# Token-choice layers rebuilt: routing and experts as one stage, the shared expert first, split weights kept for the second layer

## The chip, the cores and the metric

The kernel runs on the eight cores of one Trainium2 chip. Every core works on its own 4 of the 32 batch entries and the cores exchange nothing. The metric is the device time of the slowest core in microseconds (us).

## What is computed

The input is 32 sequences of 256 tokens of width 128. Six layers follow one another, each on the layernorm of x and added to x:

```python
x = x + 0.5 * expert_choice_ffn0(layernorm(x))   # stage a
x = x + attention0(layernorm(x))                 # stage b
x = x + 0.5 * expert_choice_ffn0(layernorm(x))   # stage c
x = x + 0.5 * token_choice_ffn1(layernorm(x))    # stage d
x = x + attention1_and_mlp(layernorm(x))         # stage e
x = x + 0.5 * token_choice_ffn1(layernorm(x))    # stage f

def token_choice_ffn1(x):      # shared_up (1,128,512), routed_up (8,128,512), *_down (...,512,128)
    probs = softmax(x @ router_w)                # 8 experts
    gates = probs where expert is in the top 2, else 0
    return gelu(x @ shared_up) @ shared_down + x \
         + sum(gates[..., e:e+1] * (gelu(x @ routed_up[e]) @ routed_down[e]) for e in range(8))
```

The change concerns stages d and f, which use the same weights. Every expert is computed for all tokens there, and the gate is applied to its hidden values.

## The kernel before

**Engines and order.** The program is written per engine: each stage is a block with one instruction list for TensorE, ScalarE, VectorE, GpSimd and SyncE, ordered by semaphores. Each engine takes its list strictly in order. A stage ends with a barrier of all engines, and `Names.close` clears the stage's semaphores and adds a barrier.

**Precision.** Expert matmuls run on fp32r operands. To keep accuracy each operand is split into a rounded part (`hi`) and a rest (`lo = value - hi`), and `three` (L427) issues three matmuls: hi*hi, lo weight*hi, hi weight*lo.

**Stages d and f before** are two blocks each. `normalise_and_route` (tags `dr`, `fr`) takes layernorm statistics of all 8 token tiles (VectorE L147 to L158, one power on GpSimd per half, L164), normalises them (L201), transposes them on TensorE (L224), stores `xT` and `xh` (ScalarE L240, L242), multiplies by the router weights (L229) and stores the logits (L245). VectorE meanwhile adds half of xn to x (L206) and makes `xl` (L210). ScalarE and GpSimd split the first two experts' weights there (`split_rounded` L415, `split_rest` L424). `experts` (tags `de`, `fe`) comes after a barrier. It has NE = 9 experts, the eight routed ones first and the shared one last with a constant gate of 0.5; each expert has two units of 512 tokens, so there are 18 units. For unit m:

- TensorE: `up(m)`, 12 matmuls into `ps_h` in two halves; `spread_gates(m)`, one matmul that spreads a row of gates (L520); `down(m-2)`, 12 matmuls into `ps_y`, which accumulates over all experts. Before the first gate, `turn_gates` transposes the gates (L509).
- ScalarE: `gelu(m)` in two halves (L558), `round_h(m-1)` in two halves (L565).
- VectorE: `rest_of_h(m-1)` in two halves (L600), `apply_gate(m)` in two halves (L595). Ahead of the loop it works out softmax, the top two and the gates (`top2_gates`).
- GpSimd: from expert 2 on, both parts of the weight split (L417, L424), in three rotating buffers, each waiting until the `down` of the expert three before has freed its buffer.
- SyncE: `load_expert` (L406, L407), two transfers of 256 KB per expert, into two raw buffers.

In stage d, SyncE also issues 20 transfers for the layer-1 attention and MLP (`loads`, L476) after the loads of expert 3 and ahead of those of expert 4. Among them are `c_aug` (83 rows of 4 KB) and `c_rows` (83 rows of 1 KB). GpSimd prepares tables from them (`prepare_layer1`) after expert 4's split.

Attention stages begin with `keep_warm` (L107), 8 matmuls whose result isn't used, and have two more at several steps.

## Time and profile before

| | us |
|---|---|
| median of 3 runs (lowest, highest) | 712.2 (711.08, 713.27) |
| the profiled execution's own time | 712.69 |
| its span, first to last instruction of its slowest core (core 2) | 710.9 |
| spans of the 8 cores | 701.8 to 710.9 |
| stage d, first statistics to the end of the last `down` | 291.2 to 423.0 |
| stage f, the same | 571.5 to 703.6 |
| TensorE, VectorE, ScalarE, GpSimd busy, share of the span | 79%, 74%, 51%, 28% |

Busy shares are averages over stages with different limits. Start times are in us from the first instruction of the span. A matmul row's duration runs to its modelled end, so back-to-back matmuls overlap in the rows, and their pace is the distance between starts.

### The profile page before, as it was taken

To read this page: it belongs to the slowest core of one execution; us is meant where nothing else is said; L and a number is where in the kernel's file an instruction comes from. 1 tells how busy PE (TensorE), PEld (TensorE's weight loads), DVE (VectorE), ACT (ScalarE), POOL (GpSimd) and SP (SyncE) were. 2 spreads that over 40 slices of the span, in tenths; PEclk is the share of its full clock that TensorE was granted. 3 is DMA by queue.
4 is the path that set the end of the run, shared out by engine and by line. 5 is a ranking of instruction groups with operands and counts; after the bars stand their busy time and mean duration, and the time that the engine had idled before them with its cause. 6 is when DMAs were issued, how large, how long until landed. Compare 5 with 4: busy or idle time off the path is not lost. (4 is left out here: it accounts for less than half of the span.)

```text
span 710.9 us, 10199 instructions; the slowest of 8 cores (701.8 to 710.9 us)
## 1 busy us (share of the span) xinstructions
PE 565.2 (79%) x3504; PEld 459.4 (65%) x3504; DVE 526.7 (74%) x1135; ACT 366.0 (51%) x558; POOL 202.4 (28%) x164
## 2 busy tenths in 40 slices
PE   2049977999950799298999987899996739899996
PEld 2039965777630699276777765788874626677774
DVE  3794867677637478669999967766748778999984
ACT  2335723666620465356666642566652325765663
POOL 3663634010011056322572205000004332233310
PEclk9998978999975689679999999999997958999999
DMA  5600000110000000252211000010100023112001
GB/s 168 157 22 2 2 0 16 30 30 21 13 0 0 1 1 2 59 128 61 61 31 31 0 1 12 22 29 23 24 2 0 1 59 90 30 31 59 1 1 30
DMA packets 29177, 22.26 MB, mean 31 GB/s; under 512 B 3807, under 2 KB 25331, under 8 KB 29126
## 3 DMA queue, kind: packets, MB, share of 16 engines
q1 hardware_dynamic: 29126, 21.61, 11.8%
q8 instruction: 29, 0.48, 0.3%
q14 instruction: 22, 0.18, 0.1%
HBM read 17.41 MB, written 0.52 MB: 25 GB/s over the span
## 5 line engine op out<-in xcount | busy, mean ns | idle before, releaser
L729 DVE CUSTOM_DVE_ANT_0 ec_sums<-ec_ps_s,k_within 128x256 f32<-128x256 f32 x128 | 48.2, 421 | 21.9 <-PE ec_ps_s L857 21.8
L600 DVE TENSOR_TENSOR fe_hl<-fe_h,fe_hh 128x1024 fp32r<-128x1024 f32 x36 | 55.7, 1589 | 7.7 <-ACT fe_hh L565 7.3
L600 DVE TENSOR_TENSOR de_hl<-de_h,de_hh 128x1024 fp32r<-128x1024 f32 x36 | 55.6, 1586 | 7.8 <-ACT de_hh L565 7.5
L723 DVE TENSOR_REDUCE b_mx<-b_ps_s 128x2 f32<-128x512 f32 x64 | 43.2, 688 | 20.4 <-PE b_ps_s L857 20.3
L565 ACT ACTIVATE fe_hh<-fe_h 128x1024 fp32r<-128x1024 f32 x36 | 37.2, 1057 | 36.6 <-DVE fe_h L595 22.8
L565 ACT ACTIVATE de_hh<-de_h 128x1024 fp32r<-128x1024 f32 x36 | 37.1, 1056 | 36.7 <-DVE de_h L595 19.7
L1018 ACT ACTIVATE ec_pT<-ec_ps_t 128x512 f32<-128x512 f32 x64 | 38.1, 598 | 29.2 <-PE ec_ps_t L879 28.0
L1018 ACT ACTIVATE b_pT<-b_ps_t 128x512 f32<-128x512 f32 x64 | 37.8, 596 | 21.6 <-PE b_ps_t L870 20.9
L595 DVE TENSOR_TENSOR fe_h<-fe_h,fe_ps_g 128x1024 f32<-128x1024 f32 x36 | 42.2, 1212 | 1.9 <-PE fe_ps_g L520 1.9
L595 DVE TENSOR_TENSOR de_h<-de_h,de_ps_g 128x1024 f32<-128x1024 f32 x36 | 42.2, 1212 | 1.9 <-PE de_ps_g L520 1.9
L870 PE MATMUL b_ps_t<-b_qm,b_kz 128*128 128x256 f32 x128 | 36.4, 320 | 3.3 <-DVE b_qm L737 2.0
L870 PE MATMUL ec_ps_t<-ec_qm,ec_kz 128*128 128x256 f32 x128 | 35.9, 312 | 1.3 <-DVE ec_qm L737 0.9
L558 ACT ACTIVATE de_h<-de_ps_h 128x1024 f32<-128x1024 f32 x36 | 34.8, 1012 | 3.1 <-PE de_ps_h L432 3.1
L857 PE MATMUL b_ps_s<-b_kz,b_qs 128*128 128x256 f32 x128 | 33.2, 293 | 3.9 <-DMA b_kz<-b_ks 2.9
L558 ACT ACTIVATE fe_h<-fe_ps_h 128x1024 f32<-128x1024 f32 x36 | 34.8, 1012 | 2.8 <-PE fe_ps_h L432 2.8
L857 PE MATMUL ec_ps_s<-ec_kz,ec_qs 128*128 128x256 f32 x128 | 32.4, 286 | 2.7 <-DMA ec_kz<-ec_ks 1.5
L1332 POOL TENSOR_SCALAR ce_spread<-k_time,ce_tg_sum 65x256 fp32r<-65x256 f32 x16 | 20.4, 1289 | 43.9 <-DVE ce_tg_sum L1376 31.4
L430 PE MATMUL fe_ps_h<-f_xh,f_wh 128*128 128x512 f32 x72 | 29.4, 408 | 3.3 <-ACT fe_h L558 2.3
L430 PE MATMUL de_ps_h<-d_xh,d_wh 128*128 128x512 f32 x72 | 29.4, 408 | 3.2 <-ACT de_h L558 2.3
L870 PEld LDWEIGHTS b_ps_t<-b_qm,b_kz 128*128 128x128 f32 x128 | 23.5, 191 | 12.9 <-ACT b_pT L1018 6.6
L430 PE MATMUL de_ps_y<-de_hh,d_wh 128*128 128x512 f32 x72 | 29.8, 414 | 0.0
L430 PE MATMUL fe_ps_y<-fe_hh,f_wh 128*128 128x512 f32 x72 | 29.8, 414 | 0.0
(513 smaller groups left out, 1788.5 us busy)
## 6 DMA issues: line engine op xcount, KB each, us to landing
w_raw<-in_L_ffn_w SPq DMA_DIRECT2D x16, 256.0 KB, 3.5
d_raw<-in_L_ffn_routed_up SPq DMA_DIRECT2D x8, 256.0 KB, 3.0
d_raw<-in_L_ffn_routed_down SPq DMA_DIRECT2D x8, 256.0 KB, 3.9
f_raw<-in_L_ffn_routed_up SPq DMA_DIRECT2D x8, 256.0 KB, 2.8
f_raw<-in_L_ffn_routed_down SPq DMA_DIRECT2D x8, 256.0 KB, 3.4
b_kz<-b_ks SPq DMA_DIRECT2D x28, 64.0 KB, 2.0
ec_kz<-ec_ks SPq DMA_DIRECT2D x28, 64.0 KB, 2.1
k_va<-in_c_sel SPq DMA_DIRECT2D x2, 512.0 KB
```

The costliest lines, as they stand in the source:

```text
L430: pe.matmul(out, wa[cols], ma, start=first, stop=False)
L558: act.activation(h[m % 2][:, HALVES[half], :], ps_h[:, HALVES[half], :], ACT.Gelu).then_inc(s_gelu[half], 1)
L565: act.activation(hh[m % 2][:, HALVES[half], :], h[m % 2][:, HALVES[half], :], ACT.Copy).then_inc(s_hi[half], 1)
L595: dve.tensor_tensor(part, part, ps_g[:, m % 2, :].unsqueeze(1).to_broadcast([P, FC // 2, UW]), ALU.mult).then_inc(s_gated[half], 1)
L600: dve.tensor_tensor(hl[m % 2][:, HALVES[half], :], h[m % 2][:, HALVES[half], :], hh[m % 2][:, HALVES[half], :].bitcast(F32), ALU.subtract) ...
L723: ins = dve.tensor_reduce(mx[:, u, :], ps_s[:, head % 2, :, :], AX.X, ALU.max)
L729: ins = dve.tensor_tensor_reduce(sums[:, head % 2, c, :], ps_s[:, head % 2, c, :], dist["within"][:, c, :], 1.0, LOWEST, ALU.add, ALU.max, ...
L857: ins = pe.matmul(ps_s[:, head % 2, c, :], qs[n % 2][:, g, c * P:(c + 1) * P], kz[n % 3][:, g, h, :], start=True, stop=True)
L870: ins = pe.matmul(ps_t[:, head % 2, c, :], kz[n % 3][:, g, h, c * P:(c + 1) * P], qm[n % 2][:, g, :], start=c == 0 or dist is None, stop=d ...
L1018: act.activation(pT[:, head % (QUADS * HG), :, :], ps_t[:, head % 2, :, :], ACT.Exp, scale=SM_SCALE).then_inc(sem["probs"], 1)
L1332: ins = eng.tensor_scalar(spread[:, e % RING, b, :], T["time"][:, :], tg_sum[:, 0, k:k + 1], None, ALU.is_equal)
```

## The change

`token_choice` replaces `token_choice_ffn` and `experts`, in stages d and f.

- Routing and experts are one block, with no barrier between them. Layernorm runs in two halves of four tiles each. TensorE starts with 8 `keep_warm` matmuls, has 2 between the two transposes and 1 between the two router products.
- The shared expert comes first (units 0 and 1). It needs no gate: its factor 0.5 is in the scale of `round_h` and `rest_of_h`. Gates are turned and spread from unit 2 on. `gelu` and `round_h` keep one order throughout. Adding half of xn to x moves behind unit 3's gate.
- All nine experts' split weights stay in SBUF (`stack_hi`, `stack_lo`). Stage d makes them; stage f loads and splits none. In stage d ScalarE rounds them (`round_weights(k)`, behind `gelu` of the even units m = 2(k-2)) and VectorE takes the rest (`rest_of_weights(k)`, behind the gate of the odd units m = 2k-3); k = 1 is done ahead of the loop. The shared expert's weights are split by GpSimd in stage b (`split_shared`, at its step 6).
- Raw weights of the shared expert and expert 1 are loaded in stage a, once that stage's own weights are split. SyncE loads stacks 2 to 8 in stage d, stack k when stack k-2 is split; the 20 layer-1 transfers stay behind stack 3 and ahead of stack 4.
- GpSimd in stage d has the two powers, one small add and `prepare_layer1` left.
- In SBUF, one of three `va` buffers goes (it wasn't read), `oT` of the expert-choice stage shares memory with `h`, two raw buffers are lent to stage a.

```diff
+def load_stack(sp, S, k):
+    if k >= 2:
+        sp.wait_ge(S["s_wl"], k - 1)
+    raw, done = S["raw"][k % 2], S["s_raw"][k % 2]
+    sp.dma_start(raw[:, 0, :], S["weights"][k][0]).then_inc(done, 16)
+    sp.dma_start(raw[:, 1, :].rearrange("p (c d) -> p c d", c=FC), S["weights"][k][1]).then_inc(done, 16)
+def token_choice(nc, tag, T, router, S, first_time, pool_late=None, loads=()):
+    NU, SHARED = NE * UNITS, UNITS
...
+            if first_time:
+                for k in range(2, NE):
+                    load_stack(sp, S, k)
+                    if k == 3:
+                        for dst, src, done in loads:
+                            sp.dma_start(dst, src).then_inc(done, 16)
         @block.gpsimd
         def _(pool):
-            pool.tensor_tensor(both[:, :], ident[0:2 * NE, 0:NE], ident[0:2 * NE, NE:2 * NE], ALU.add).then_inc(s_both, 1)
-            for e in range(AHEAD, NE):
-                if e >= SPLIT_BUFS:
-                    pool.wait_ge(s_down, (e - SPLIT_BUFS + 1) * UNITS)
-                split_rounded(pool, B, e)
-                split_rest(pool, B, e)
-                if e in pool_after:
-                    pool_after[e](pool)
+            for u in range(UNITS):
+                layernorm_rstd(pool, T, tmp, s_var, s_rstd, tiles(u), u)
+            pool.tensor_tensor(both[:, :], ident[0:2 * E, 0:E], ident[0:2 * E, E:2 * E], ALU.add).then_inc(s_both, 1)
+            if pool_late:
+                pool_late(pool)
...
+            def turn_x(u):
+                pe.wait_ge(s_xn, u + 1)
+                for k in range(UT):
+                    ins = pe.transpose(ps_g[:, u, k * P:(k + 1) * P], xn[:, u * UT + k, :], ident[:, :])
+                ins.then_inc(s_tp, 1)
+            def route(u):
+                pe.wait_ge(s_xT, u + 1)
+                for k in range(UT):
+                    ins = pe.matmul(ps_y[:, u, k * E:(k + 1) * E], xT[:, u, k * P:(k + 1) * P], router[:, :], start=True, stop=True)
+                ins.then_inc(s_lg, 1)
             def up(m):
-                if i == 0:
-                    pe.wait_ge(s_wl, e + 1)
+                if first_time and i == 0:
+                    pe.wait_ge(S["s_wl"], e + 1)
+                if m < UNITS:
+                    pe.wait_ge(s_xh, m + 1)
+                    pe.wait_ge(s_xl, m + 1)
...
-                if m >= 2:
-                    pe.wait_ge(s_gated[1], m - 1)
+                if m >= SHARED + 2:
+                    pe.wait_ge(s_gated[1], m - SHARED - 1)
                 else:
                     pe.wait_ge(s_both, 1)
-                    pe.wait_ge(s_gT, m + 1)
-                pe.matmul(ps_g[:, m % 2, :], both[:, e:e + 1].to_broadcast([2 * NE, P]), gT[:, i, :], start=True, stop=True).then_inc(s_spread, 1)
+                    pe.wait_ge(s_gT, i + 1)
+                pe.matmul(ps_g[:, m % 2, :], both[:, e - 1:e].to_broadcast([2 * E, P]), gT[:, i, :], start=True, stop=True).then_inc(s_spread, 1)
...
+            keep_warm(pe, T, ps_h[:, 0, :], 8)
+            turn_x(0)
+            keep_warm(pe, T, ps_h[:, 0, :], 2)
+            turn_x(1)
+            route(0)
+            keep_warm(pe, T, ps_h[:, 0, :], 1)
+            route(1)
             for m in range(NU + 2):
                 if m < NU:
                     up(m)
-                if m == 1:
+                if m == SHARED:
                     turn_gates()
-                    spread_gates(0)
-                if 1 <= m < NU:
+                if SHARED <= m < NU:
                     spread_gates(m)
                 if m >= 2:
                     down(m - 2)
...
+            def round_weights(k):
+                act.wait_ge(S["s_raw"][k % 2], 32 * (k // 2 + 1))
+                act.activation(wh[k][:, :, :], S["raw"][k % 2][:, :, :], ACT.Copy).then_inc(S["s_wh"], 1)
...
-                    act.wait_ge(s_gated[half], m + 1)
-                    act.activation(hh[m % 2][:, HALVES[half], :], h[m % 2][:, HALVES[half], :], ACT.Copy).then_inc(s_hi[half], 1)
+                    if m < SHARED:
+                        act.wait_ge(s_gelu[half], m + 1)
+                    else:
+                        act.wait_ge(s_gated[half], m - SHARED + 1)
+                    act.activation(hh[m % 2][:, HALVES[half], :], h[m % 2][:, HALVES[half], :], ACT.Copy,
+                                   scale=0.5 if m < SHARED else 1.0).then_inc(s_hi[half], 1)
+            act.activation(warm[:, :], ident[:, 0:1], ACT.Exp)
+            if first_time:
+                round_weights(1)
+            for u in range(UNITS):
+                act.wait_ge(s_tp, u + 1)
+                act.activation(xT[:, u, :], ps_g[:, u, :], ACT.Copy).then_inc(s_xT, 1)
+                act.activation(xh[:, u * UW:(u + 1) * UW], ps_g[:, u, :], ACT.Copy).then_inc(s_xh, 1)
+            for u in range(UNITS):
+                act.wait_ge(s_lg, u + 1)
+                act.activation(T["logits"][:, u * UT:(u + 1) * UT, :],
+                               ps_y[:, u, 0:UT * E].rearrange("p (t e) -> p t e", e=E), ACT.Copy).then_inc(s_lgc, 1)
+            act.wait_ge(s_in, 1)
+            act.activation(T["logits"][:, :, :], T["logits"][:, :, :], ACT.Exp).then_inc(s_out, 1)
             for m in range(NU + 1):
-                if m == 1:
-                    gelu(1)
+                if m >= 1:
+                    round_h(m - 1)
+                if m < NU:
+                    gelu(m)
+                if m == SHARED:
                     for i in range(UNITS):
                         act.wait_ge(s_turn, i + 1)
-                        act.activation(gT[:, i, :], ps_g[0:2 * NE, i, :], ACT.Copy).then_inc(s_gT, 1)
-                if m >= 1:
-                    round_h(m - 1)
-                if m < NU and m != 1:
-                    gelu(m)
+                        act.activation(gT[:, i, :], ps_g[0:2 * E, i, :], ACT.Copy).then_inc(s_gT, 1)
+                if first_time and m % 2 == 0 and m // 2 + 2 < NE:
+                    round_weights(m // 2 + 2)
...
+            def rest_of_weights(k, parts):
+                dve.wait_ge(S["s_wh"], k + 1)
+                ins = dve.tensor_tensor(wl[k][:, parts, :], S["raw"][k % 2][:, parts, :], wh[k][:, parts, :].bitcast(F32), ALU.subtract)
+                if parts.stop == 2:
+                    ins.then_inc(S["s_wl"], 1)
...
+                    dst, src, rounded = (t[m % 2][:, HALVES[half], :] for t in (hl, h, hh))
+                    if m < SHARED:
+                        dve.scalar_tensor_tensor(dst, src, 0.5, rounded.bitcast(F32), ALU.mult, ALU.subtract).then_inc(s_lo[half], 1)
+                    else:
+                        dve.tensor_tensor(dst, src, rounded.bitcast(F32), ALU.subtract).then_inc(s_lo[half], 1)
+            for u in range(UNITS):
+                layernorm_stats(dve, T, st, tmp, s_stats, s_var, tiles(u), u)
+            for u in range(UNITS):
+                dve.wait_ge(s_rstd, u + 1)
+                for t in range(u * UT, (u + 1) * UT):
+                    ins = dve.tensor_scalar(xn[:, t, :], x[:, t, :], mean[:, t:t + 1], rstd[:, t:t + 1], ALU.subtract, ALU.mult)
+                ins.then_inc(s_xn, 1)
+            if first_time:
+                rest_of_weights(1, slice(0, 1))
+            for u in range(UNITS):
+                dve.wait_ge(s_xh, u + 1)
+                dve.tensor_tensor(xl[:, cols], ps_g[:, u, :], xh[:, cols].bitcast(F32), ALU.subtract).then_inc(s_xl, 1)
+            dve.wait_ge(s_lgc, UNITS)
+            top2_gates(dve, chain, (s_in, s_out), nc, T, n, gates[:, :, :])
+            if first_time:
+                rest_of_weights(1, slice(1, 2))
             for m in range(NU + 1):
                 if m >= 1:
                     rest_of_h(m - 1)
-                if m < NU:
+                if SHARED <= m < NU:
                     apply_gate(m)
+                if first_time and m % 2 == 1 and m // 2 + 2 < NE:
+                    rest_of_weights(m // 2 + 2, slice(0, 2))
+                if m == SHARED + 1:
+                    dve.wait_ge(s_xn, UNITS)
+                    dve.scalar_tensor_tensor(x[:, :, :], xn[:, :, :], 0.5, x[:, :, :], ALU.mult, ALU.add)
...
+                if beside and s == 6:
+                    beside(pool)
...
+            if loads:
+                sp.wait_ge(W["buffers"]["s_wl"], E)
+            for dst, src, done in loads:
+                sp.dma_start(dst, src).then_inc(done, 16)
...
+        def split_shared(pool):
+            pool.wait_ge(S["s_raw"][0], 32)
+            raw, hi, lo = S["raw"][0], S["wh"][0], S["wl"][0]
+            pool.tensor_copy(hi[:, :, :], raw[:, :, :]).then_inc(S["s_wh"], 1)
+            pool.wait_ge(S["s_wh"], 1)
+            for part in range(2):
+                for cols in (slice(0, F // 2), slice(F // 2, F)):
+                    ins = pool.tensor_tensor(lo[:, part, cols], raw[:, part, cols], hi[:, part, cols].bitcast(F32), ALU.subtract)
+            ins.then_inc(S["s_wl"], 1)
...
...
-        token_choice_ffn(nc, "d", T, router1, expert_weights, {4: prepare_layer1}, [(*pair, s_l1) for pair in layer1_loads])
+        token_choice(nc, "d", T, router1, S, True, prepare_layer1, [(*pair, s_l1) for pair in layer1_loads])
...
-        token_choice_ffn(nc, "f", T, router1, expert_weights)
+        token_choice(nc, "f", T, router1, S, False)
```

## Rows read from the trace of the kernel before

**Rows 1.** Windows of stage f: length, busy us (instructions), then clock, DMA share, GB/s.
```profile
610.00:630.00 20.00, 20.00 (x83) 15.24 (x84) 18.99 (x14) 13.65 (x15) 8.92 (x4) 1.00 0.09 26
```

The five pairs are PE, PEld, DVE, ACT and POOL in all window rows.

**Rows 2.** Timeline of TensorE, one unit of stage f (start, us, engine, line, operation).
```profile
640.39 0.50 PE L430 MATMUL fe_ps_y<-fe_hh,f_wh 128*128 128x512 f32 x1
...
643.25 0.39 PE L430 MATMUL fe_ps_h<-f_xh,f_wh 128*128 128x512 f32 x1
...
645.74 0.39 PE L432 MATMUL fe_ps_h<-f_xl,f_wh 128*128 128x512 f32 x1
...
646.49 0.50 PE L430 MATMUL fe_ps_y<-fe_hh,f_wh 128*128 128x512 f32 x1
```

**Rows 3.** Instructions on tile fe_h: line, count, ns min/median/max, first and last start.
```profile
L558 ACT ACTIVATE fe_h<-fe_ps_h x36: 1002/1010/1027, 590.0 to 695.0; 128x1024 f32<-128x1024 f32 x36
...
L565 ACT ACTIVATE fe_hh<-fe_h x36: 1044/1061/1065, 598.8 to 699.3; 128x1024 fp32r<-128x1024 f32 x36
L600 DVE TENSOR_TENSOR fe_hl<-fe_h,fe_hh x36: 1217/1226/3422, 599.9 to 700.5; 128x1024 fp32r<-128x1024 f32 x36
```

**Rows 4.** Timeline, stage f from its entry to the last down.
```profile
571.54 1.65 DVE L147 BATCH_NORM_STATS2 fr_st<-k_x 128x6 f32<-128x128 f32 x8 [1.00 <-PEq L140]
...
574.19 2.02 POOL L164 TENSOR_TENSOR k_rstd<-fr_tmp,k_neg_half 128x4 f32<-128x4 f32 x2 [5.83 <-DVE fr_tmp L158]
...
575.31 6.33 DVE L201 TENSOR_SCALAR f_xn<-k_x,k_mean,k_rstd 128x128 f32<-128x128 f32 x8 [1.20 <-POOL k_rstd L164]
576.29 2.35 POOL L424 TENSOR_TENSOR f_wl<-f_raw,f_wh 128x1024 fp32r<-128x1024 f32 x1
...
582.61 3.42 PE L229 MATMUL fr_ps_l<-k_router,fr_xT 128*128 128x8 f32 x16
...
587.84 1.28 ACT L558 ACT_TABLE_LOAD   x1
...
601.28 0.50 PE L430 MATMUL fe_ps_y<-fe_hh,f_wh 128*128 128x512 f32 x1
...
606.56 0.50 PE L430 MATMUL fe_ps_h<-f_xh,f_wh 128*128 128x512 f32 x1 [2.26 <-ACT fe_h L558]
...
703.33 0.39 PE L432 MATMUL fe_ps_y<-fe_hl,f_wh 128*128 128x512 f32 x1
```

**Rows 5.** Timeline, stage d: entry, two links of the gate chain, first down.
```profile
291.20 1.65 DVE L147 BATCH_NORM_STATS2 dr_st<-k_x 128x6 f32<-128x128 f32 x8 [1.16 <-PEq L140]
...
307.36 0.22 DVE L256 TENSOR_REDUCE de_red<-d_logits 128x8 f32<-128x64 f32 x1 [0.32 <-ACT d_logits L551]
...
311.19 0.98 DVE L277 TENSOR_SCALAR de_key<-de_left 128x64 f32<-128x64 f32 x1
...
320.70 0.50 PE L430 MATMUL de_ps_y<-de_hh,d_wh 128*128 128x512 f32 x1
```

**Rows 6.** Timeline, the same normalising in stage c, which splits no weights.
```profile
207.34 2.14 DVE L201 TENSOR_SCALAR c_xn<-k_x,k_mean,k_rstd 128x128 f32<-128x128 f32 x8 [1.23 <-POOL k_rstd L164]
```

**Rows 7.** Windows at attention entries: core 2 (stages b, e), then core 0 (b).
```profile
106.00:108.00 2.00, 0.99 (x3) 0.27 (x2) 1.85 (x3) 0.00 (x0) 1.80 (x2) 0.74 0.00 0
432.00:434.00 2.00, 2.00 (x6) 1.52 (x5) 1.05 (x9) 0.58 (x2) 0.77 (x1) 0.50 0.00 0
...
106.00:108.00 2.00, 1.95 (x7) 1.52 (x7) 1.90 (x13) 0.38 (x1) 0.00 (x0) 0.50 0.00 0
```

**Rows 8.** SyncE's issues in stage d: loads of expert 3, layer-1 transfers, expert 4.
```profile
307.33 0.50 SPq L406 DMA_DIRECT2D d_raw<-in_L_ffn_routed_up  x1
...
315.77 0.29 SPq L476 DMA_DIRECT2D k_rawaug<-in_c_aug  x1
...
333.01 0.81 SPq L406 DMA_DIRECT2D d_raw<-in_L_ffn_routed_up  x1
```

**Rows 9.** Two windows of stage d: length, clock, DMA share, GB/s.
```profile
322.00:324.00 2.00, 1.00 0.06 27
...
334.00:336.00 2.00, 1.00 0.92 172
```

More of the change, by code:

```diff
@@ L383, in _, with weight_buffers @@
                                         rows[:, g, c, :].rearrange("p (b e) -> p b e", e=E))
-def weight_buffers(n, raw, split, by_act):
-    return {"raw": [n.sb(f"raw{b}", [P, 2, F]) for b in range(raw)],
+def weight_buffers(n, raw, split, by_act, lent):
+    return {"raw": lent + [n.sb(f"raw{b}", [P, 2, F]) for b in range(len(lent), raw)],
             "wh": [n.sb(f"wh{b}", [P, 2, F], F32R) for b in range(split)],
@@ L464, in experts, with tiles @@
         block = ctx.enter_context(nc.Block())
-        def unit(m):
-            return m // UNITS, m % UNITS
+        def tiles(u):
+            return slice(u * UT, (u + 1) * UT)
         @block.sync
         def _(sp):
-            for e in range(AHEAD, NE):
-                load_expert(sp, B, weights, e)
-                if e == 2 * AHEAD - 1:
-                    for dst, src, done in loads:
-                        sp.dma_start(dst, src).then_inc(done, 16)
+            if first_time:
[4 more added lines that the diff above has]
+                            sp.dma_start(dst, src).then_inc(done, 16)
@@ L1275, in _, with chosen_ffn @@
                         second(u - 1)
[L1278 removed]
+def chosen_ffn(nc, tag, T, W, split_here, pool_first=None, loads=()):
     x, ident, slots, gates = T["x"], T["ident"], T["slots"], T["gates"]
@@ L1545, in _, with expert_choice_ffn @@
                 act.activation(oT[:, k * 512:(k + 1) * 512], ps_o[:, k, :], ACT.Copy).then_inc(s_oT, 1)
-def expert_choice_ffn(nc, tag, T, W, ahead, pool_experts=None, loads=()):
+def expert_choice_ffn(nc, tag, T, W, ahead, pool_experts=None, loads=(), late_loads=()):
     with ExitStack() as ctx:
@@ L1553, in expert_choice_ffn @@
                  xn=n.sb("xn", [P, TILES, D]), xn_hi=n.sb("xn_hi", [P, TILES, D], F32R), xn_lo=n.sb("xn_lo", [P, TILES, D], F32R))
[L1554 removed]
+        normalise_and_route(nc, tag + "r", T, W["router"], ahead=ahead, loads=loads)
         gates_expert_choice(nc, tag + "g", T, ahead)
[L1556 to L1568 removed]
+        chosen_ffn(nc, tag + "e", T, W, ahead["gathering"], pool_experts, late_loads)
 def program(nc, A, out):
@@ L1595, in program @@
         down = "(c f) d -> f c d"
-        expert_weights = [(A["L1_ffn_routed_up"][e], A["L1_ffn_routed_down"][e].rearrange(down, f=P)) for e in range(E)] + [
-            (A["L1_ffn_shared_up"][0], A["L1_ffn_shared_down"][0].rearrange(down, f=P))]
+        S = {"weights": [(A["L1_ffn_shared_up"][0], A["L1_ffn_shared_down"][0].rearrange(down, f=P))] + [
+                 (A["L1_ffn_routed_up"][e], A["L1_ffn_routed_down"][e].rearrange(down, f=P)) for e in range(E)],
+             "raw": [n.sb(f"rawstack{b}", [P, 2, F]) for b in range(2)], "wh": [n.sb("stack_hi0", [P, 2, F], F32R)], "wl": [n.sb("stack_lo0", [P, 2, F], F32R)],
+             "s_raw": [n.sem(f"stack_in{b}") for b in range(2)], "s_wh": n.sem("stack_hi"), "s_wl": n.sem("stack_lo")}
         start_loads = [(T["x"][:, :, :], A["L0_attn_x"].rearrange("b (c p) d -> p (b c) d", p=P)), (T["ident"][:, :], A["c_ident"]),
@@ L1617, in prepare_layer0 @@
             zero_attention(pool)
+        first_stacks = [(dst, src, S["s_raw"][k]) for k in range(2) for dst, src in
+                        ((S["raw"][k][:, 0, :], S["weights"][k][0]), (S["raw"][k][:, 1, :].rearrange("p (c d) -> p c d", c=FC), S["weights"][k][1]))]
         with ExitStack() as c:
             m = Names(nc, c, "w0")
-            W0 = {"b1": m.sb("b1", [P, E, FC]), "b2": m.sb("b2", [P, E]), "router": router0, "buffers": weight_buffers(m, 3, E, E)}
+            W0 = {"b1": m.sb("b1", [P, E, FC]), "b2": m.sb("b2", [P, E]), "router": router0, "buffers": weight_buffers(m, 3, E, E, S["raw"])}
             layer0_weights = [(A["L0_ffn_w1"][e], A["L0_ffn_w2"][e].rearrange(down, f=P)) for e in range(E)]
@@ L1642, in program @@
                             for r, g, c in ((2, E - 2, E), (0, 0, 0)))
-            expert_choice_ffn(nc, "a", T, W0, first, prepare_layer0, [(*pair, s_l0) for pair in layer0_loads])
-            attention(nc, "b", T, attn0, None, T["x"], True)
+            expert_choice_ffn(nc, "a", T, W0, first, prepare_layer0, [(*pair, s_l0) for pair in layer0_loads], first_stacks)
+            attention(nc, "b", T, attn0, None, T["x"], True, split_shared)
             expert_choice_ffn(nc, "c", T, W0, later)
+        S["wh"] += [n.sb(f"stack_hi{k}", [P, 2, F], F32R) for k in range(1, E + 1)]
+        S["wl"] += [n.sb(f"stack_lo{k}", [P, 2, F], F32R) for k in range(1, E + 1)]
         mlp = {"o": n.sb("wo", [P, D]), "up": n.sb("w1", [P, F]), "down": n.sb("w2", [P, FC, D]), "b1": n.sb("bf1", [P, FC])}
```

96 lines of the change are left out of this document (40 added, 56 removed).

## The prediction

> **What bounds the kernel now.** I read the list of cores first: core 2 is the slowest (710.9 us of span) and has only its own work, so one core's trace is enough, with one caution on the clock below. Then the page's slices showed where stages d and f lie, and windows of 20 us inside them showed one engine without a gap: TensorE is busy 20.00 of 20.00 us at full clock, VectorE 18.99, ScalarE 13.65 [rows 1]. VectorE's share looks close to a bound, so I asked what it consists of. Its rest_of_h has a median of 1.23 us and a longest of 3.42 [rows 3], and the long ones stand where GpSimd's weight splits run beside them. TensorE doesn't wait for it. The timeline of one unit gives TensorE's own pace: from one down's start to the next 646.49 - 640.39 = 6.10 us; an up of 12 matmuls takes 645.74 - 643.25 + 0.23 = 2.72 (0.2264 apart), say 2.73 with the small steps, so 24 matmuls are 5.46 and a gate spread with its seams costs 0.64 [rows 2]. Nothing in the change lowers the number of expert matmuls. What can be won is outside this pace: the entry of each stage, before and around the first units.
>
> The entries are long. In stage f, 29.8 us pass from the first statistics to the start of down(0) (571.5 to 601.3), and in stage d 29.5 (291.2 to 320.7) [rows 4, 5]. From there to the end of the last down are 703.56 - 601.28 = 102.3 us, the same in stage d. The work in it is 18 downs and 15 ups at 2.73 and 15 spreads at 0.64, together 99.7. The missing 2.6 is nearly one gap: TensorE stands 2.26 us ahead of up(3), for gelu(2), which ScalarE reaches late behind gated units [rows 4].
>
> **Stage f, with t = 0 at its first statistics.** I lay the new lists out, engine by engine.
>
> Statistics in halves: 4 x 0.21 and a chain of 0.9, so the first half's variance is there at 1.8 and the second's at 3.5. GpSimd takes 1.0 per power [rows 4]: 2.9 and 4.6. Normalising: before, 8 tiles took 6.33 us beside GpSimd's split [rows 4] and 2.14 in stage c without it [rows 6]. The split is gone, so 4 x 0.27 per half: ready at 4.7 and 5.8. The residual add, 1.2 on VectorE, is out of the entry.
>
> TensorE's clock decides the next part. In stage b the same 8 keep_warm matmuls start at half clock, and the clock rises during or right behind them: 0.74 over the window in which they end on core 2. Core 0 stayed at 0.50 there [rows 7]; it is the one of the 8 cores that did, the other six repeat core 2. Stages d and f enter at half clock as stage b does, and x arrives 4.7 us after the start in both. I take the clock as risen. Then: transposes 0.6 each, done at 5.4 and 6.6; ScalarE's four copies at 0.6 until 7.9; routing products, 0.21 apiece at half clock (3.42 for 16 [rows 4]), about 0.14 at full, so 1.1 per half, done by 8.6. Logits stored 9.0, two VectorE steps, Exp done 9.8. The table load of 1.28 [rows 4] ends at 11.1. By then up(0), from 8.6 on, has its first half done. Before, a block's barrier stood in this stretch too.
>
> Then ScalarE sets the pace: it has gelu(0), round_h(0), gelu(1), round_h(1), gelu(2) at 2.02 and 2.11 per unit of two halves [rows 3], less small overlaps: 13.1, 15.2, 17.2, 19.3, 21.4. TensorE waits for it, at up(1) 0.8 and at up(2) 1.4. VectorE's gate chain takes 3.83 (307.36 to 311.19 [rows 5]) and four small steps, 4.85 together: ready at 14.7, no longer in anybody's way. The gates' copy comes behind gelu(2) at 22.0, the spread ends 22.4, down(0) starts at 22.5. That is 7.3 earlier than 29.8. Behind it gelu(2) is done, so the gap of rows 4 is gone as well: 99.7 to the end instead of 102.3, 2.6 less. **Stage f: 9.8 us less.** Loading and splitting no weights there gains nothing beyond the faster normalising; before, it was hidden.
>
> Where the clock doesn't rise before up(0), the routing part takes 3.0 longer and so does the whole entry: 6.8 instead of 9.8. Later waits of 1.4 to 2 us needn't lower it: it stayed at full through the 2.26 of rows 4.
>
> **Stage d** has the same layout and the weights besides. ScalarE's rounding of stack 2 (1.06) sits between gelu(0) and round_h(0): down(0) at 23.5, 6.0 earlier than 29.5. With the 2.6, 8.6. In the pace: ScalarE gets 1.06 per two units and is busy about 4.2 of 6.1 per unit; VectorE gets 1.22 and has 2.45 + 2.42 per unit, so (9.7 + 1.2) of 12.2 per pair, and no GpSimd splits lengthen it any more. Both fit. GpSimd's cover for these splits goes, and the cost is hidden by VectorE's own idle time; without that idle it would be 1.2 us per expert.
>
> What is late next is a load. SyncE issues stack 3 when stack 1 is split: VectorE's second half of it comes behind the gate chain, 9.8 + 4.85 + 0.6 = 15.3, so the issue is at about 15.4 (before: 307.3 - 291.2 = 16.1). Then come the 20 transfers and then stack 4. Before, expert 4's load was issued 333.01 - 307.33 = 25.7 us behind expert 3's [rows 8]. The reason is visible: c_aug is issued at 315.8, and from then on the DMA engines show 0.06 busy and 27 GB/s [rows 9], one of 16. c_aug and c_rows, 332 + 83 KB, take 15.4 us at that rate, until 332, which is when the queue moves. By a second reading, a backlog of the loads ahead, the hold would shorten, as 0.5 MB less is queued then: by 2 us at 250 GB/s. The rule in the Trainium skill, "DMA: Bandwidth & Descriptors" (section on why a DMA increments its semaphore by 16), is that a transfer is split over the largest number of engines up to 16 that divides its row count, so 83 rows, a prime number, run on one. By that rule the hold keeps its length, and by the backlog reading stage d would be 2 us better. I take the full length. Stack 4 is issued at 15.4 + 25.7 = 41.1. Its 512 KB behind the last table, at the 172 GB/s of rows 9 from 334 on, are there at 337.3, 4.3 behind the issue: 45.4.
>
> Before, the split of expert 4 waited for its buffer until long after that, so nobody felt the hold. Now ScalarE rounds stack 4 behind gelu(4), which ends at 39.4 or earlier, and its list is strict: round_h(4) and gelu(5) are queued behind that wait. They end (first half of gelu(5)) at 45.4 + 1.06 + 2.11 + 1.0 + 0.1 = 49.7. TensorE's up(6) is due at 23.5 + 4 x 2.73 + 3 x 2.73 + 3 x 0.64 = 44.5. **A stand of 5.2 us.** Bounds: 1 us if the queue frees 4 us sooner, 8 if landing takes the longest seen of 6.3 us and the issue comes a little later. In a stand that long the clock falls: at the entry of stage e, behind 2.7 us of idle, it was at half (1.2 GHz) over a window in which TensorE worked throughout [rows 7]. In the entries it came back after some 4 us of work, half of which is lost: 2.0. Stacks 5 to 8 are issued about 12 us or more ahead of need. **Stage d: 8.6 - 5.2 - 2.0 = 1.4 us less.** If the clock isn't up at its entry, everything up to stack 3's issue shifts by 3.0, and stage d is 1.6 longer than before.
>
> **The rest.** In stage b GpSimd works 1.0 + 4 x 0.6 for the shared expert's weights, where it has several slots to spare. VectorE's maxima read PSUM. 0, at most 0.6, a piece in front of a small SBUF operation. Stage a: four loads into an idle queue, one memset less, 0.
>
> **The sum.** Profiled execution 712.69 (span 710.9 and 1.8 around it) - 9.8 - 1.4 = 701.5. Its own time lies 0.5 above the median of 712.2, so 701.0 on the median's scale. I add 2.0: about 1.0 because a core whose clock misses the rise may become the slowest, and 1.0 for a dozen handoffs between engines that I set at nearly nothing. **703.0 us.**
>
> **Rivals.**
> - *Stack 4 is in time.* For it: nothing else is on the DMA engines, and c_aug could start sooner. Against: one engine's rate. No stand and no fall of the clock, 7.2 less: 695.8. Chance 0.17.
> - *The warming misses* in both stages on the core that counts. For it: core 0 in stage b. Against: seven of eight. 3.0 each: 709.0; in one stage 706. Chance 0.20, 706 and beyond.
> - *Slower than before: every stack comes late.* Stack k+2 is issued only when VectorE has split stack k, and one late stack pushes the next. Each late one costs ScalarE's wait and a fall of the clock, up to 7.2. It decides from two late stacks on (9.2 / 7.2) with landings above about 14 us; all of 5 to 8 would give 703 + 29 = 732. The longest landing was 6.3. Chance 0.04.
> - *The entry isn't shortened*, since the gates are still on the way: then only the normalising helps, 4 us per stage, less the stand: 711. Against: units 0 and 1 need no gate. Chance 0.04.
>
> The forecast has 0.55; its own range is 699.5 to 706. The range of 8 in 10 reaches from 695 (stack 4 in time) to 709 (clock). 0.3% is what a measurement of this kernel can tell from no change. Faster by over that: the forecast, stack 4 in time and the clock cases, 0.92; within: 0.03; slower: 0.05.
>
> **What would show it.** In f: normalising at 0.27 a tile, down(0) 22 to 23 us behind the first statistics, no gap ahead of up(3), 99.7 to the end. In d: stack 4's issue about 25 us behind stack 3's, ScalarE waiting for raw weights at its fifth rounding, TensorE standing some 5 us ahead of up(6) with the clock at half behind it. The prediction is wrong if that stand is missing, if VectorE falls behind in d, or if the clock is at half in up(0) on most cores.

## The result, and the profile after

The changed kernel takes 709.5 us (median of 9 executions, 708.65 to 710.28) against 711.3 for the kernel before on the same chip. The ratio is 0.9971, 95% interval 0.9958 to 0.9984. So it is faster by 0.3%, not by 1.3%. The forecast of 703.0 is 6.5 us too low, and 709.5 lies just outside the range. In some executions, whatever the kernel, the cores of a die show a lower granted clock than the others over long stretches; their times are left out, here and below.

First the list of cores of the changed kernel (span, mean granted clock), in its execution of 708.65 us.

```profile
core 2: 696.0 us, clock 0.938
...
core 7: 706.9 us, clock 0.913
die 0 (median of its cores): 702.2 us, clock 0.923
die 1 (median of its cores): 701.5 us, clock 0.923
```

The cores are 10.9 us apart, and the slowest core has the lowest clock, the fastest the highest. In this execution the mean core ends at 701.5, where in the profiled one before it ended at 707.4. That difference of 5.8 us flatters the change: over its nine executions the mean core ends at 703.4 on average and the slowest at 707.6, and over eleven of the kernel before, taken beside the last experiments, it was 706.5 and 710.0. So the mean core gained some 3 us, and the slowest a little less. Two of the cores show what sets them apart. This is TensorE's timeline at the entry of stage f, core 2 first, to its first down.

```profile
565.70 3.44 PE L110 MATMUL f_ps_h<-k_sel 128*128 128x512 f32 x8 [7.41 <-PEq L139]
570.48 0.66 PE L494 MATMUL f_ps_g<-k_ident,f_xn 128*128 128x128 f32 x4 [1.34 <-DVE f_xn L651]
...
572.16 0.96 PE L500 MATMUL f_ps_y<-k_router,f_xT 128*128 128x8 f32 x8
...
574.10 0.47 PE L420 MATMUL f_ps_h<-f_xh,k_stack_hi 128*128 128x512 f32 x1
...
586.93 0.50 PE L420 MATMUL f_ps_y<-f_hh,k_stack_hi 128*128 128x512 f32 x1
```

The same on core 7:

```profile
571.79 3.75 PE L110 MATMUL f_ps_h<-k_sel 128*128 128x512 f32 x8 [7.41 <-PEq L139]
576.57 1.12 PE L494 MATMUL f_ps_g<-k_ident,f_xn 128*128 128x128 f32 x4 [1.03 <-DVE f_xn L651]
...
579.18 1.72 PE L500 MATMUL f_ps_y<-k_router,f_xT 128*128 128x8 f32 x8
...
582.88 0.77 PE L420 MATMUL f_ps_h<-f_xh,k_stack_hi 128*128 128x512 f32 x1
...
597.61 0.50 PE L420 MATMUL f_ps_y<-f_hh,k_stack_hi 128*128 128x512 f32 x1
```

Eight routing products take 0.96 us on core 2 and 1.72 on core 7: their duration tells the clock in every trace below. On core 2 the clock rose during the warming matmuls and the first down stands 21.2 us behind the entry; on core 7 it did not, and it stands at 25.8. The windows of core 7 (length, five busy times, clock, DMA share, GB/s) show the rise only 16 us into the stage, although TensorE had been busy 2.00 of 2.00 us long before:

```profile
578.00:580.00 2.00, 2.00 (x11) 1.80 (x9) 0.69 (x1) 1.38 (x4) 0.00 (x0) 0.50 0.00 0
586.00:588.00 2.00, 2.00 (x7) 1.55 (x6) 1.73 (x9) 0.85 (x1) 0.00 (x0) 0.56 0.00 0
588.00:590.00 2.00, 2.00 (x10) 1.57 (x9) 0.78 (x4) 1.82 (x2) 0.00 (x0) 1.00 0.00 0
```

Of the 16 entries (8 cores, stages d and f), 7 came at the risen clock (in one of them, core 2 in stage d, the rise came late, 7.9 us in). Core 7 missed it in both, as cores 1 and 3 did. No core was risen at these entries before the change; that stage's routing lasted 3.42 for 16 products [rows 4].

The entry of stage f answers to [rows 4] otherwise as laid out: normalising takes 2.31 us for 8 tiles instead of 6.33, and the gap ahead of up(3) is gone.

```profile
575.39 2.31 DVE L651 TENSOR_SCALAR f_xn<-k_x,k_mean,k_rstd 128x128 f32<-128x128 f32 x8
```

TensorE in stage d on core 7, whose first statistics start at 288.3, to its first down:

```profile
288.40 3.75 PE L110 MATMUL d_ps_h<-k_sel 128*128 128x512 f32 x8 [1.98 <-PEq L139]
...
309.69 0.47 PE L420 MATMUL d_ps_h<-d_xh,k_stack_hi 128*128 128x512 f32 x1 [2.16 <-ACT d_h L581]
...
315.16 0.50 PE L420 MATMUL d_ps_y<-d_hh,k_stack_hi 128*128 128x512 f32 x1
```

26.8 us, where [rows 5] had 29.5. Then SyncE's issues (start, time at the queue's head), which answer to [rows 8]:

```profile
306.05 0.33 SPq L430 DMA_DIRECT2D k_rawstack<-in_L_ffn_routed_up  x1
...
313.67 0.38 SPq L479 DMA_DIRECT2D k_rawaug<-in_c_aug  x1
314.10 4.31 SPq L479 DMA_DIRECT2D k_rawrows<-in_c_rows  x1
318.45 10.71 SPq L479 DMA_DIRECT2D k_bqk<-in_L_attn_bq  x1
...
330.62 0.82 SPq L430 DMA_DIRECT2D k_rawstack<-in_L_ffn_routed_up  x1
```

Stack 4 is issued 24.6 us behind stack 3. The load of bq stands 10.71 us at the queue's head, but what moves meanwhile isn't its data, rows of 4 bytes. The DMA packets between 319 and 329 us on core 7 are all between 2 and 8 KB, as are c_aug's rows of 4 KB:

```profile
DMA packets 65, 0.27 MB, mean 27 GB/s; under 512 B 0, under 2 KB 0, under 8 KB 65
```

ScalarE stands for stack 4, and TensorE for ScalarE; two windows behind the stand show the clock:

```profile
337.18 1.06 ACT L574 ACTIVATE k_stack_hi<-k_rawstack 128x1024 fp32r<-128x1024 f32 x1 [8.86 <-DMA k_rawstack<-in_L_ffn_routed_down]
```

```profile
341.19 0.47 PE L420 MATMUL d_ps_h<-d_xh,k_stack_hi 128*128 128x512 f32 x1 [4.28 <-ACT d_h L581]
```

```profile
342.00:344.00 2.00, 2.00 (x6) 1.58 (x5) 2.00 (x3) 1.06 (x2) 1.74 (x4) 0.50 0.00 0
...
346.00:348.00 2.00, 2.00 (x9) 1.56 (x9) 2.00 (x2) 1.83 (x2) 1.88 (x2) 1.00 0.92 260
```

The stand was foreseen, in its place and nearly in its size. What was not foreseen is in this timeline of one unit of stage f on core 7, which answers to [rows 2]:

```profile
653.65 0.50 PE L420 MATMUL f_ps_y<-f_hh,k_stack_hi 128*128 128x512 f32 x1
...
656.55 0.39 PE L420 MATMUL f_ps_h<-f_xh,k_stack_hi 128*128 128x512 f32 x1
...
659.13 0.39 PE L422 MATMUL f_ps_h<-f_xl,k_stack_hi 128*128 128x512 f32 x1
...
659.88 0.50 PE L420 MATMUL f_ps_y<-f_hh,k_stack_hi 128*128 128x512 f32 x1
```

From down to down it is 6.23 us instead of 6.10, with no gap in it. An up's first and last start are 2.58 apart, 0.2345 per matmul, where it was 2.49 or 0.2264. The clock is 1.00 and the shapes are the same. The same spacings, within 1 ns, repeat on all cores in both stages. From the first down to the end of the last, stage f takes 101.9 us on every core, not 99.7.

### The profile page after: what moved, and what is told of

The parts are those of the page before. It is cut to its first block and busy times, and to the rows that moved or that the text cites. A ratio compares the mean times of both kernels' runs of the same rounds, so it can differ in the third digit from the quotient of the medians.

```text
span 706.9 us, 10120 instructions; the slowest of 8 cores (696.0 to 706.9 us)
## 1 busy us (share of the span) xinstructions
PE 575.6 (81%) x3522; PEld 464.8 (66%) x3522; DVE 488.4 (69%) x1148; ACT 367.4 (52%) x562; POOL 137.4 (19%) x135
## 5 line engine op out<-in xcount | busy, mean ns | idle before, releaser
L591 ACT ACTIVATE f_hh<-f_h 128x1024 fp32r<-128x1024 f32 x36 | 36.2, 1055 | 39.0 <-PE f_ps_y L422 39.0
L644 DVE TENSOR_TENSOR f_hl<-f_h,f_hh 128x1024 fp32r<-128x1024 f32 x32 | 37.8, 1222 | 24.6 <-ACT f_hh L591 24.6
L644 DVE TENSOR_TENSOR d_hl<-d_h,d_hh 128x1024 fp32r<-128x1024 f32 x32 | 38.9, 1258 | 22.9 <-ACT d_hh L591 22.8
L591 ACT ACTIVATE d_hh<-d_h 128x1024 fp32r<-128x1024 f32 x36 | 36.4, 1055 | 30.3 <-PE d_ps_y L422 27.5
L635 DVE TENSOR_TENSOR f_h<-f_h,f_ps_g 128x1024 f32<-128x1024 f32 x32 | 37.5, 1215 | 1.4 <-PE f_ps_g L534 1.4
L635 DVE TENSOR_TENSOR d_h<-d_h,d_ps_g 128x1024 f32<-128x1024 f32 x32 | 37.5, 1214 | 1.5 <-PE d_ps_g L534 1.5
L420 PE MATMUL d_ps_h<-d_xh,k_stack_hi 128*128 128x512 f32 x72 | 30.5, 423 | 6.4 <-ACT d_h L581 6.4
L581 ACT ACTIVATE d_h<-d_ps_h 128x1024 f32<-128x1024 f32 x36 | 34.7, 1013 | 1.8 <-PE d_ps_h L422 1.8
L581 ACT ACTIVATE f_h<-f_ps_h 128x1024 f32<-128x1024 f32 x36 | 34.7, 1012 | 1.8 <-PE f_ps_h L422 1.8
L421 PE MATMUL d_ps_h<-d_xh,k_stack_lo 128*128 128x512 f32 x72 | 30.1, 418 | 0.0
```

Source lines behind the costliest of these rows:

```text
L420: pe.matmul(out, wa[cols], ma, start=first, stop=False)
L421: pe.matmul(out, wb[cols], ma, start=False, stop=False)
L581: act.activation(h[m % 2][:, HALVES[half], :], ps_h[:, HALVES[half], :], ACT.Gelu).then_inc(s_gelu[half], 1)
L591: act.activation(hh[m % 2][:, HALVES[half], :], h[m % 2][:, HALVES[half], :], ACT.Copy, scale=0.5 if m < SHARED else 1.0).then_inc(s_hi[ha ...
L635: dve.tensor_tensor(part, part, ps_g[:, m % 2, :].unsqueeze(1).to_broadcast([P, FC // 2, UW]), ALU.mult).then_inc(s_gated[half], 1)
L644: dve.tensor_tensor(dst, src, rounded.bitcast(F32), ALU.subtract).then_inc(s_lo[half], 1)
```

## The experiments

Four numbers per core and stage are used: entry (first statistics to the first down), run (first down to the end of the last), the gap ahead of up(6), and the spacing of expert matmuls. Times without a count of executions are of one execution.

**1. Is the slower pace a matter of where the buffers lie?** The change moved every one of them. Buffers lie one behind another in the order of their declaration, so an unused tensor of 32 bytes per partition shifts all that follow. The first kernel shifts weights, x and h together:

```
+        n.sb("pad0", [P, 8])
         S = {"weights": [(A["L1_ffn_shared_up"][0], ...
```

> The changed kernel with one unused tensor of 32 bytes per partition ahead of the first weight stack, so that everything behind it lies 32 bytes higher: the weight stacks and h go from addresses that are multiples of 64 bytes to ones that are 32 beyond such a multiple (as they lay before the change), the high and low parts of x the other way. Theory A (placement of the stationary operand sets the pace): the steady spacing of the expert matmuls falls from 0.233 us back to 0.2267 in both up and down, the run from first down to last down of the last stage falls from 101.9 us to about 99.7. Theory B (placement of the moving operand): down falls to 0.2267 (its moving h is back at 32 beyond), up stays at 0.233. Rival C (placement is not it; the pace belongs to the instruction order or to the number of stacks kept): both stay at 0.233 and the run at 101.9.

Run 101.9 us in stage f on all cores, and every spacing as in the changed kernel, within 1 ns. (Its time is one of those left out.) The second has two pads more, around the high and low parts of x:

```
+        n.sb("pad1", [P, 8])
         xh, xl = (n.sb(k, [P, TILES * P], F32R) for k in ("xh", "xl"))
+        n.sb("pad2", [P, 8])
```

> As the last one, with two further pads around the high and low parts of x, so that weights, x and h all lie 32 bytes beyond a multiple of 64, as they all did before the change. Theories A and B: both up and down at 0.2267 us, the last stage's run 99.7. Rival C: 0.233 and 101.9 as in the changed kernel.

Run 101.1; the spacing within an up is now an even 0.2333 instead of 0.230 to 0.238. From its first start to its last a down takes 2.65 us, where it was 2.67 in the changed kernel and 2.63 before. Neither value of the theories, but a change, from the 64 bytes of padding around x. The reverse, 32 bytes ahead of everything in the kernel before:

> The reverse test: the kernel before with 32 bytes of pad ahead of its weight buffers, so that weights, x and h all go to multiples of 64 bytes. Theories A and B: its spacing rises from 0.2267 to 0.233 us in both token-choice stages and its run from first to last down by about 2.2 us in each (100.7 to 103 in the last stage). Rival C: it stays at 0.2267 and nothing moves.

Nothing moved: spacing 0.2267, best run 99.7, 710.5 us beside 712.1. Theories A and B, as stated (the operand's own address), fell with e1 and e3. Rival C fell with e2, where the order of instructions and the number of stacks stayed and the spacing moved. What distinguishes e2 from the other two is that x and h moved against the weights. From the declared sizes, the distances modulo 4096 bytes from the weight stacks to x and to h were 3840 and 0 before the change, and they are 672 and 1216 in the changed kernel (in e1 too), 704 and 1280 in e2.

**2. The stand.** One edit: the layer-1 transfers behind the last stack.

```
-                    if k == 3:
+                    if k == NE - 1:
                         for dst, src, done in loads:
```

> The changed kernel with the twenty transfers of the following stage's weights issued behind the last weight stack instead of behind the fourth; nothing else is touched. Theory: the stand of 3.5 to 6.5 us ahead of the up projection of unit 6 in the first token-choice stage is there because the load of stack 4 waits behind these twenty transfers (the third-last of them holds the queue 10.7 us); it goes, the clock of no core falls for it, and the stage's run from first down to last down falls from 105 to 110.5 us to about 102. Rival: the stand moves to another stack because ScalarE and VectorE cannot split stacks in time, then the run stays above 105; or the following attention starts late because its constants arrive late, then the stage after it starts as late as now although the token-choice stage is shorter.

The stand is gone on all cores; stage d's run is 101.9 (105.2 to 110.5 before this edit), no clock falls. Stack 4 follows stack 3 by 3.4 us (SyncE on core 3):

```profile
302.68 0.33 SPq L430 DMA_DIRECT2D k_rawstack<-in_L_ffn_routed_up  x1
...
306.08 0.33 SPq L430 DMA_DIRECT2D k_rawstack<-in_L_ffn_routed_up  x1
...
357.54 0.43 SPq L431 DMA_DIRECT2D k_rawstack<-in_L_ffn_routed_down  x1
358.01 0.50 SPq L479 DMA_DIRECT2D k_wo<-in_L_attn_Wo  x1
...
369.53 6.71 SPq L479 DMA_DIRECT2D k_bqk<-in_L_attn_bq  x1
376.28 4.88 SPq L479 DMA_DIRECT2D k_bqk<-in_L_attn_bk  x1
```

The transfers still hold the queue (from c_aug's issue to the last, 364.77 to 381.67, 16.9 us), but it is through them 30 us ahead of the stage's end, and nobody waits. From the end of stage d's run to the entry of f it is 147.8 us on core 3, against 148.7 on core 7 of the changed kernel, so the next attention isn't late. 702.8 us beside 712.1.

**3. Distances.** On top of that edit, the old distances, exactly: two buffers (rows, b2) move ahead of the stacks, three small ones (st, tmp, warm) ahead of xn, and one pad of 320 bytes.

```
+        early = {"rows": n.sb("rows", [AUG, SEQ], F32R), "b2": n.sb("b2", [P, D])}
         S = {"weights": ...
...
+        st, tmp = n.sb("st", [P, TILES, 6]), n.sb("tmp", [P, 2, TILES])
+        warm = n.sb("warm", [P, 1])
+        n.sb("pad", [P, 80])
         xn = n.sb("xn", [P, TILES, D])
```

> The kernel of the last experiment (layer-1 transfers behind the last stack), and the buffers laid out so that the distance between weight stack and moving operand, modulo 4096 bytes, is what it was before the change: x starts 256 bytes short of the weights and h level with them (after the change the distances were 672 and 1216). The earlier pads showed that shifting everything together changes no spacing at all, while shifting x and h against the weights does. Theory D (relative placement): up returns to 0.2267 us and down to 0.231, 0.236, 0.228, 0.233, 0.231 and then 0.2267, the run from first to last down falls from 101.9 to 99.7 us in both token-choice stages, and the kernel gains 4.4 us on the last experiment. Rival C (the instruction order): the spacing stays at 0.233 and the run at 101.9.

Run 99.7 in both stages on all 8 cores. The unit of stage f on core 7 (its clock had risen as well):

```profile
641.23 0.50 PE L420 MATMUL f_ps_y<-f_hh,k_stack_hi 128*128 128x512 f32 x1
...
644.09 0.39 PE L420 MATMUL f_ps_h<-f_xh,k_stack_hi 128*128 128x512 f32 x1
...
646.58 0.39 PE L422 MATMUL f_ps_h<-f_xl,k_stack_hi 128*128 128x512 f32 x1
...
647.33 0.50 PE L420 MATMUL f_ps_y<-f_hh,k_stack_hi 128*128 128x512 f32 x1
```

647.33 - 641.23 = 6.10, as in [rows 2]. 700.35 us; the slowest core missed the rise in both stages (spans 685.5 to 698.5).

Are the distances themselves needed, or a class of them? Pads of 96 and 224 bytes in place of the reordering give 768 and 1536:

> Layer-1 transfers last; pads put x 768 bytes and h 1536 bytes beyond the weight stacks modulo 4096 (after the change 672 and 1216, before it 3840 and 0). Theory (any distance that is a multiple of 256 bytes gives the fast spacing): run 99.7 and spacing 0.2267 as with the old distances. Rival (the distance itself counts): another spacing, up at 0.233 or above, the run at 101 to 102.

Run 99.7 everywhere, the spacings those of e5: the theory, for x and h both at such distances. It isn't the whole rule: in e2 h lay at 1280, a multiple of 256 too, and a down took 2.65 and not 2.63. And the reverse in the kernel before, with pads of 3168 bytes ahead of its weight buffers and 1216 behind them:

> The reverse test in the kernel before: two pads, ahead of its weight buffers and behind them, give x and h the distances that they have after the change (672 and 1216 modulo 4096). Theory (relative placement): its up and down spacings rise from 0.2267 to 0.2342 and 0.233, its shortest run from 99.7 to 101.9 and the other values (100.7, 102.3, 103.9, by how long the clock stayed low) by 2.2 each, and the kernel is about 4 us slower. Rival (something else of the changed program): spacing and run stay as they were.

Its runs are 102.8, 104.3 and 105.9 where they were 100.7, 102.3 and 103.9, and the time is 716.9, beside a median of 712.5 (one execution). One unit of its stage f on core 2:

```profile
640.56 0.39 PE L430 MATMUL fe_ps_h<-f_xh,f_wh 128*128 128x512 f32 x1
...
643.13 0.40 PE L432 MATMUL fe_ps_h<-f_xl,f_wh 128*128 128x512 f32 x1
...
643.88 0.50 PE L430 MATMUL fe_ps_y<-fe_hh,f_wh 128*128 128x512 f32 x1
...
646.78 0.39 PE L430 MATMUL fe_ps_h<-f_xh,f_wh 128*128 128x512 f32 x1
```

An up's first and last start are 643.13 - 640.56 = 2.57 apart, where [rows 2] has 2.49. From a down's start to the next up's it is 2.90, as in the changed kernel (656.55 - 653.65), where [rows 2] has 643.25 - 640.39 = 2.86. So the distance makes the slower pace with the old instructions, and takes it away with the new ones.

**4. The clock at the entry.** All with the layer-1 transfers last. The first edit changes the number of warming matmuls ahead of the first transposes alone; the next two change it between them and between the routing halves as well, to 14, 3 and 2, and to none:

```
-            keep_warm(pe, T, ps_h[:, 0, :], 8)
+            keep_warm(pe, T, ps_h[:, 0, :], 11)
```

> Layer-1 transfers last, and 11 instead of 8 warming matmuls ahead of the first transposes, so that TensorE has no pause before normalised x arrives (now 1.0 to 1.3 us). So far 33 of 64 core-stages came into the token-choice stages at the risen clock. Theory (the pause spoils the rise): nearly all 16 core-stages risen, first down at 21 to 22.5 us after entry instead of 25.8 to 27 on the cold ones. Rival (the rise depends on when the stage begins, not on three more matmuls): again about half, and the cold ones 0.4 us later than before.

(The count of 33 was one too high; it is 32.) All 16 entries came at the risen clock: 22.2 us to the first down in stage d on every core, 21.2 to 21.4 in stage f. 694.3 us. On core 7 the burst now lasts until x is there:

```profile
558.85 5.03 PE L110 MATMUL f_ps_h<-k_sel 128*128 128x512 f32 x11 [7.41 <-PEq L139]
563.68 1.01 PE L494 MATMUL f_ps_g<-k_ident,f_xn 128*128 128x128 f32 x4
...
565.43 1.01 PE L500 MATMUL f_ps_y<-k_router,f_xT 128*128 128x8 f32 x8
```

The burst itself is still at the low clock (8 took 3.75, three more at 0.43 make 5.03), and the rise comes right behind it: the routing products are at 1.01 instead of 1.71. The pause of 1.0 ahead of the transposes is gone. It isn't gone everywhere: where the clock rose inside the burst, the faster burst ends early and a pause of up to 0.7 stays, and the clock stays risen through it. Core 1 in stage d:

```profile
286.97 4.10 PE L110 MATMUL d_ps_h<-k_sel 128*128 128x512 f32 x11 [1.89 <-PEq L139]
291.75 0.66 PE L494 MATMUL d_ps_g<-k_ident,d_xn 128*128 128x128 f32 x4 [0.68 <-DVE d_xn L651]
```

> Layer-1 transfers last, and 14, 3 and 2 warming matmuls in place of 8, 2 and 1. Theory: more work ahead of the rise makes it certain, all core-stages risen; where the clock is low, the first transposes wait for the burst (14 at 0.43 us end 6.4 us after entry, x is there at 4.7), so up to 1.7 us are paid, and the first down lies at 22 to 24. Rival (phase, not amount): half of the core-stages stay cold and lie at 28 us, and the kernel is slower than with 8.

Again all 16, and the price is paid: first downs at 22.4 to 23.7 in d, 21.5 to 22.7 in f; 696.1 us. The burst of 14 took 6.25 on core 7, past the arrival of x at 4.7.

> Layer-1 transfers last, and no warming matmul in the token-choice stages. Theory: all 16 core-stages come in cold, first down at 25 to 26 us in the last stage (25.8 with warming that missed, less up to 0.9 us for the filler between transposes and routing); the stage-wise mean loses about half of 4.6 us each. Rival: the rise comes at about the same point of the up projections anyway, and without the filler the cold entry is as short as the mean of now, so that warming is worth nothing.

All 16 cold, first down at 26.0 to 26.6 in d, 25.1 in f (24.1 on one core); 702.8 us, the same as e4 with its 8 (one execution each, on two chips). On core 7, routing at the low clock:

```profile
569.34 2.30 PE L494 MATMUL f_ps_g<-k_ident,f_xn 128*128 128x128 f32 x8 [12.17 <-DVE f_xn L651]
571.43 3.42 PE L500 MATMUL f_ps_y<-k_router,f_xT 128*128 128x8 f32 x16
```

So in stage f a warming that misses is 0.7 us worse than none, and one that hits is 3.9 better. With 8 matmuls over all six kernels that had them, 45 of 96 entries were risen; with 11 or 14 (four kernels), 64 of 64. The granted clock shows when: with 8, 43 rises came 2.8 to 4.5 us behind the first warming matmul, two at about 8, and the other 51 at 15.4 to 16.5. With 11 or 14 all came at 2.8 to 6.2, and 41 of these 64 later than 4.6, when a burst of 8 would have been over. A kernel that takes the time of its slowest core has little from a rise that half the entries get: by these two executions, 8 warming matmuls were worth nothing.

**5. Together.**

> The changed kernel with all three repairs: the layer-1 transfers behind the last stack, 11 warming matmuls ahead of the first transposes, and the old distances between weights and moving operands. If the three are independent, each core-stage has its first down at 21.2 to 22.2 us after entry and a run of 99.7, so the two stages together are 4.4 us shorter than with the first two repairs (691 to 694 us): 687 to 690, and 0.967 to 0.972 of the time before. Rival (a shorter stage meets a new wait, for the transfers or the constants of the next attention): over 692.

> The kernel of the look with 11 warming matmuls and the layer-1 transfers last, timed on the same chip as the last one. Expected 692 to 695 us (0.975 to 0.979 of the time before), and 4.4 us above the kernel with all three repairs if relative placement is worth 2.2 us in each of two stages.

With all three: 690.4 us (690.03 to 690.66, 4 executions), 0.9701 of the time before, 0.9678 to 0.9723. Entries 22.2 to 22.5 and 21.2 to 21.4, runs 99.7, spans within 3.0 us of each other. With two: 696.2 and 697.9 in two executions, too few for an interval, and a little above its expectation. The difference of about 6 is more than the 4.4 of the runs, and that of the mean cores in the profiles, 690.2 and 687.1, is less. The 4.4 itself is read from the runs of all cores. On the slowest cores (4 with two repairs, 0 with three) the spans differ by 5.6 though both came to stage d at the same time, 290.2 and 290.1: 4.4 is in the runs, and about 1.6 lies between stages d and f, where the two kernels are the same. Why isn't known.

## Why the prediction was wrong

The two entries and runs on the core that sets the time, in us:

| | predicted | core 7 after | mean of the cores at the risen clock |
|---|---|---|---|
| stage d, entry | 23.5 | 26.8 | 22.5 |
| stage d, run | 99.7 + 5.2 + 2.0 | 108.0 | 109.7 |
| stage f, entry | 22.5 | 25.8 | 21.2 |
| stage f, run | 99.7 | 101.9 | 101.9 |

The predicted terms add to 252.6, the measured to 262.5: 9.9 more. Outside the two stages core 7 is 2.6 shorter than core 2 was before (it came to stage d at 288.3, not 291.2). 699.7 of predicted span + 9.9 - 2.6 = 707.0; its span is 706.9. (That is the fastest of the nine executions, 0.8 us below their median.) So 7.3 net would have been needed in place of the 2.0 that I had added for what couldn't be foreseen. Of the 9.9, the two entries without the rise are 6.6 and the slower pace 4.4, less 1.1 by which the stand and its clock came out smaller.

- **"I take the clock as risen": this failed, and cost most.** Seven of eight cores in stage b [rows 7] were taken as the chance of one core. But the time is that of the slowest of eight, each with two entries: even at seven in eight, and with entries that don't depend on each other, all 16 risen has a chance of only 0.875^16 = 0.12. The measured share was 7 of 16. The rival had this case, at 0.20 and 706 to 709; it should have been the forecast. That its 709.0 lies so near to 709.5 is in part luck, as the 4.4 of the pace isn't in it. The miss was mis-sized too: not 3.0 but 4.6 in each entry (25.8 to 21.2), since the rise came only at the end of up(0). The Trainium skill, "TensorE: Matmul & The Clock Gate" (What's actually happening), says that the moment of the rise varies with when a kernel's work begins, as the chip's watch on activity isn't restarted by it. By that rule the same 8 matmuls can hit on one core and miss on another, and the 45 of 96 are in line with that.
- **The pace of 99.7, "unchanged": this failed.** I costed the kept weights and the new buffers at nothing, because the number of expert matmuls stayed. They moved the operands against each other, and 432 matmuls took 2.2 us more in each stage, 4.4 in all. No row of before could show this term; e5, e11 and e12 show it, the last in the old kernel.
- **The entry of stage f** was right in mechanism, with every wait in its place: at the risen clock 21.2 instead of 22.5, better by 1.3, mostly because up(1) and up(2) wait 0.6 and not 0.8 and 1.4. The gap ahead of up(3) went.
- **The stand in stage d** was right: predicted 5.2 us, with the issue 25.7 behind stack 3's; measured 3.5 to 6.5 from start to start (the row's idle time is 0.4 less), issue 24.6. The clock fell behind it on five cores, for 1.5 to 2.5 (predicted 2.0), and held on the three with the shortest stands. e4 shows the cause. The hold of the queue kept its length: 17.0 us from c_aug's issue to stack 4's, before 333.01 - 315.77 = 17.2, although less was queued ahead. So of my two readings the backlog's was wrong. The Trainium skill's rule on how many engines share a transfer's rows ("DMA: Bandwidth & Descriptors", why a DMA increments its semaphore by 16) agrees with that, and with a DMA share of 0.06 at 27 GB/s in both kernels. But "from then on" was misread: behind c_aug's issue at 315.8 the DMA engines were busy for 4 us more (a share of 0.63 at 158 GB/s in the window from 318 to 320), and the slow stretch begins at 320 only. From there to 332, 12 us at 27 GB/s are 324 KB, about c_aug's 332 alone. That c_aug and c_rows together, counted from 315.8, gave nearly the same end was luck.
- **Rivals.** Stack 4 wasn't in time; no second stack was late; the entry was shortened. None of the three came; the first had 0.17, the others 0.04 each.
- **"Faster by over 0.3%"**, at 0.92, isn't shown: the ratio gives 0.29%, a little under that bound, and its interval, 0.16% to 0.42%, reaches to both sides of it. That the kernel is faster at all is clear.

## What to carry to other kernels

Where the time is that of the slowest of several cores, cost a chance event by the chance that any core misses it; let the warming last until the first real work arrives, or weigh leaving it out. A change that moves buffers needs the distance between stationary and moving operands checked, as the spacing of matmuls in one steady unit tells within 0.1 us. Before a queue is given long transfers, look at the next short one behind them that somebody will need.

## What was new of the hardware

- The spacing of 128x512 matmuls at full clock depends on the distance of the moving operand from the stationary one. Distances modulo 4096 of 3840 and 0, and of 768 and 1536 (all multiples of 256), gave 2.49 us from an up's first start to its last (0.2267 per matmul) and 2.63 for a down; 672 and 1216 gave 2.57 to 2.58 and 2.67; 704 and 1280 gave 2.57 and 2.65. So 1280, a multiple of 256, was not as fast as the others, and the rule stays open. Shifting all by 32 bytes did nothing. In the rows weight loads run beside matmuls (PEld 15.24 us busy beside PE's 20.00 [rows 1]); that their reads and those of the moving operand get in each other's way would explain it, but no run shows the reads themselves.
- The clock rose in time in 45 of 96 entries with 8 warming matmuls and a pause of about 1 us behind them, and in 64 of 64 with 11 or 14, where no pause was left before the rise. Which of the two did it, the three more or the missing pause, wasn't tried apart. Where the rise was missed with 8, it came 15.4 to 16.5 us in, and nowhere between 8.4 and that.
